# First-row-group probabilities of an attention/expert kernel: f16 halves and DMA transposes in place of f32 TensorE transposes

## The chip, the cores and the metric

The kernel runs on one core of a Trainium2 chip. The metric is the device time of that core in microseconds (us), the median of the runs shown.

## What is computed

Two blocks read the same normalised input `xn` and are joined by a gate. Cut to what matters:

```python
x = L0_attn_x                      # (2, 1024, 128) f32
xn = layernorm(x)
# attention: 16 heads of 64, causal
q, k, v = (einsum('ahe,bce->bach', W, xn) for W in (W_Q, W_K, W_V))
attn = softmax(where(causal, einsum('bach,baCh->bacC', k, q), -1e10) / sqrt(64))
z = einsum('bacC,baCh->bach', attn, v)
s = einsum('aeh,bach->bce', W_O, z)
# experts: 64 experts, top 3 per token, at most 64 tokens each
g = silu(ffn(xn, gate_w, gate_b, w1, b1, w2, b2))    # gelu(x w1 + b1) w2 + b2
return x + s * g
```

## The kernel before

**Iterations.** The heads are worked in eight pairs, one pair in an iteration `p`: `first` (p = 0), `second` (p = 1), five `mid` iterations (p = 2 to 6, one hardware loop), `last` (p = 7), and a short `end`. Each of the iterations 2 to 6 also does five pairs of experts.

**Items and steps.** An iteration has 32 steps. Step `s` computes the scores of item `t = s`: one 128-row tile `i` (0 to 7) of one batch `b` and one head `h` of the pair (`row_tile`: b = t // 16, i = (t % 16) // 2, h = t % 2). The causal row tile `i` has `i + 1` blocks of 128 columns. TensorE makes the scores in PSUM (`ps_s`, two buffers, L597 to L600), VectorE takes the row minimum (L1026), and ScalarE the exponentials into `probs` (L766, four slots, so item t + 4 reuses the slot of item t). Scores of item t wait for the exponentials of item t - 2.

**Transposes and PV.** In step s TensorE also transposes the blocks of item s - 2 in f32 into `ps_t` (L612). ScalarE copies them to `probsT` (L785) and, for the rows 4 to 7, VectorE copies the first four blocks (L1041). Four row tiles of both heads make a row group `g`: g = 0 is i = 0 to 3 (items 0 to 7 of batch 0, items 16 to 23 of batch 1), g = 1 is i = 4 to 7. When a group's transposes are done, the use `("pv", b, g)` multiplies `v_sb` by `probsT` in f32 (L661): head 0 fills the PSUM partitions 0 to 63, head 1 the partitions 64 to 127.

**Other uses.** Everything else on TensorE (projections `q`, `k`, `v`, row sums, `pv`, `out`, and the expert steps `tok`, `up`, `hidT`, `down`) takes one of the two banks `ps_m` in an order written out by hand, by step, in the table `MIDDLE`. The lines of it that the prediction uses:

```python
4: [("out", 1, 1), ("hidT", 0)],   11: [("k", 1, 0), ("k", 1, 1)],   15: [("pv", 0, 0)],
19: [("tok", 2), ("up", 1)],       20: [("down", 4)],               23: [("k", 0, 0), ("pv", 0, 1)],
26: [("rsum", 1, 0), ("k", 0, 1)], 27: [("pv", 1, 0)],
```

**The SyncE queue.** SyncE (SP) issues all direct transfers, in program order, and waits in that order. In a `mid` iteration: weights of the next pair (`load_heads`), `load_up(2)`; after `out` of step 4, `load_wo` (L351); after both `k` of batch 1 (step 11), `stack(1)`, twelve transfers (L359) that bring `q_hl`, `k_hh`, `k_ll` of batch 1 into the form that step 16 needs; `load_up(3)`; after `up` of expert pair 1 (step 19), `load_up(4)` (L364 to L368); then five times `results_out` (L482, L373, L376), each a store and four loads; then, after both `k` of batch 0 (step 26), `stack(0)`, whose data step 0 of the next iteration needs.

**GpSimd** sets constants at the start, scatters tokens into the experts' slots in `first` and `second` (L521), and gathers the results at the end (L530). In the `mid` iterations it does nothing.

Of the kernel before, what the change touches and what calls it, by code (L numbers as in the profile page):

```python
# [42 lines left out]
F16 = mybir.dt.float16  # L43
# [6 lines left out]
P = 128  # L50
# [28 lines left out]
def chunk_plan():  # L79

    number, n = {}, 0
    for t in range(ITEMS):
        for c in range(row_tile(t)[1] // GRP + 1):
            number[t, c] = n
            n += 1
    return number
# [46 lines left out]
CHUNK = chunk_plan()  # L133
PLAN = {kind: misc_plan(kind) for kind in KINDS}
CHUNKS = len(CHUNK)
# [7 lines left out]
assert CHUNKS % 2 == USES["mid"] % 2 == 0  # L143
# [16 lines left out]
def build(nc, x, wq, wk, wv, wo, gate_w, gate_b, w1, b1, w2, b2, out):  # L160
# [6 lines left out]
    with ExitStack() as ctx:  # L167
# [43 lines left out]
        z_sb = sb("z_sb", [P, 2, W4])  # L211
# [6 lines left out]
        tokT = sb("tokT", [P, 2, P])  # L218
        hid = sb("hid", [P, MID_FFN, HID])
        hidT = sb("hidT", [P, 2, HB, P])  # L220
        y_sb = sb("y_sb", [P, MID_FFN, D])
# [10 lines left out]
        from_slot = sb("from_slot", [P, TILES * K], U32)  # L232

# [45 lines left out]
        pool_chain = sem("pool_chain")  # L279

# [60 lines left out]
        def _(sp):  # L341
# [19 lines left out]

            def load_up(pair, e):
# [32 lines left out]
            def body(p, kind):  # L395
# [18 lines left out]
                if kind != "first":  # L414
                    out_made = number(misc(p, kind, ("out", 1, 1))[2] + 1)
                split = number(p + 1)
# [24 lines left out]
                if kind != "first":  # L441
                    sp.wait_ge(misc_ready, out_made)
                    load_wo(p)
                if kind == "last":
# [20 lines left out]
                for e in range(MID_FFN):  # L465
                    results_out(e)

# [24 lines left out]
        def _(pool):  # L492
# [25 lines left out]
            for t in range(TILES):  # L518
                for k in range(K):
# [3 lines left out]
                                            oob_is_err=False).then_inc(scattered, 16)  # L523

# [11 lines left out]
        def _(pe):  # L536
# [45 lines left out]
            def body(p, kind):  # L582
# [20 lines left out]
                def transposes(p, t):  # L603

                    b, i, h = row_tile(t)
                    pe.wait_ge(exp_ready, p * ITEMS + t + 1)
                    for c in range(i // GRP + 1):
                        n = CHUNK[t, c]
                        if not isinstance(p, int) or p or n >= 2:
                            pe.wait_ge(t_done[n % 2], p * (CHUNKS // 2) + n // 2)  # L610
                        for j in range(GRP * c, min(GRP * c + GRP, i + 1)):
                            last = pe.transpose(ps_t[n % 2][:, P * (j % GRP):P * (j % GRP) + P],  # L612
# [3 lines left out]
                def misc_use(use):  # L616
# [27 lines left out]
                    if what == "pv":  # L644
                        _, b, g = use
                        q = p - 1 if b and g else p
                        last_item = 2 * ROWS * b + 8 * g + 7

                        for m in (CHUNK[last_item, g], CHUNK[last_item, g] - 1):
                            pe.wait_ge(t_done[m % 2], q * (CHUNKS // 2) + m // 2 + 1)  # L650

# [5 lines left out]
                        tiles = GRP * (g + 1)  # L657
                        for j in range(tiles):
# [38 lines left out]
                for s in range(ITEMS):  # L697
                    if kind != "end":
                        scores(s)
                    if s < 2 and kind != "first":  # L700
                        transposes(p - 1, ITEMS - 2 + s)
                    if s >= 2 and kind != "end":
                        transposes(p, s - 2)
# [7 lines left out]
        def _(act):  # L711
# [42 lines left out]
            def body(p, kind):  # L754
                steps = PLAN[kind][0]

                def exponentials(t):
# [3 lines left out]
                    if t >= SLOTS:  # L761
                        act.wait_ge(t_ready, p * CHUNKS + CHUNK[t - SLOTS, row_tile(t - SLOTS)[1] // GRP] + 1)
                    elif kind != "first":
                        u = ITEMS + t - SLOTS
                        act.wait_ge(t_ready, (p - 1) * CHUNKS + CHUNK[u, 1] + 1)
# [4 lines left out]
                def chunk(p, t):  # L770

                    b, i, h = row_tile(t)
                    g = i // GRP
                    n = CHUNK[t, g]
# [8 lines left out]
                    act.wait_ge(t_ready, p * CHUNKS + n + 1)  # L783
                    m = i % GRP + 1
                    act.activation(probsT[g][:, h, GRP * g:i + 1, P * (i % GRP):P * (i % GRP) + P],  # L785
                                   ps_t[n % 2][:, 0:P * m].rearrange("p (a b) -> p a b", b=P),
                                   ACT.Copy).then_inc(t_done[n % 2], 1)
# [7 lines left out]
                def consume(use):  # L795
# [14 lines left out]
                    elif what == "rsum":  # L810
                        _, b, g = use

                        if (b, g) == (1, 0):
                            wait_misc_done(act, p, kind, ("pv", 0, 0))
                        elif (b, g) == (0, 1) and kind != "first":
                            wait_misc_done(act, p, kind, ("pv", 1, 1))
# [327 lines left out]
```

## Time and profile before

| | |
|---|---|
| median of 3 runs | 698.06 us (697.53 to 699.08) |
| span of the profiled execution | 696.7 us |
| busy: TensorE (PE), VectorE (DVE), ScalarE (ACT), GpSimd (POOL) | 90%, 64%, 63%, 14% |
| one `mid` iteration, PE start to start | 78.29 us |
| granted TensorE clock in the `mid` iterations | 1.00 of full |

The profiled execution is taken by its span, first to last instruction; its own time is not listed apart, and the median of the timed runs lies 1.4 us above the span. Times in the trace count from the start of the span. PE is the matmul side of TensorE, PEld its weight load, SPq the queue of transfers that SyncE issues; a matmul's shown length holds its pipeline, so what matmuls cost is read from one start to the next.

### The profile page before, as it was taken

What the parts mean: (1) busy time and instruction counts of PE and PEld (TensorE: products, weight loads), DVE (VectorE), ACT (ScalarE), POOL (GpSimd) and SP (SyncE); (2) the same over time, 40 slices, a digit from 0 to 9 for tenths busy, and PEclk for the clock granted to TensorE, in tenths of its full rate; (3) what the DMA queues carried; (4) which work ended last, traced back from release to release, by engine and by line L of the source; (5) the groups of instructions that cost most, each with busy time, mean ns of one, the idle gap of its engine ahead of it and who ended that gap; (6) DMA issues with size and microseconds to landing.
All of it is one profiled execution on the core that took longest, in us unless ns stands there. A gap on an engine that the chain in (4) does not pass through costs nothing.

```text
span 696.7 us, 15188 instructions
## 1 busy us (share of the span) xinstructions
PE 630.2 (90%) x4888; PEld 407.9 (59%) x4888; DVE 443.5 (64%) x834; ACT 435.8 (63%) x1032; POOL 100.1 (14%) x113
## 2 busy tenths in 40 slices
PE   3688998299999999999999999999999999998980
PEld 1555565155667756666667756666667756575540
DVE  7589574165756758475756758475756758466783
ACT  3365664256587656866587656866587756877540
POOL 2001777200000000000000000000000000017773
PEclk9699999589999999999999999999999999999995
DMA  3604140545650577145750477145750477126223
GB/s 98 205 1 99 38 119 16 149 102 172 169 177 18 129 217 212 60 115 149 191 174 18 125 231 197 57 121 145 191 172 21 124 230 189 45 82 180 52 54 83
DMA packets 66068, 85.82 MB, mean 123 GB/s; under 512 B 10280, under 2 KB 31164, under 8 KB 66032
## 3 DMA queue, kind: packets, MB, share of 16 engines
q1 hardware_dynamic: 62960, 80.84, 42.3%
q0 software_dynamic: 3072, 4.52, 2.6%
q8 instruction: 20, 0.33, 0.2%
q14 instruction: 16, 0.13, 0.1%
HBM read 53.54 MB, written 8.39 MB: 89 GB/s over the span
## 4 chain that ended last, share of the span: by engine, by line
PE 69%; POOL 12%; DVE 8%; issue 6%; DMA 2%; ACT 2%; POOLq 1%; SPq 0%; DVEq 0%; ACTq 0%
PE ps_t L612 14%; PE ps_m L661 14%; PE ps_s L597 8%; PE ps_s L598 7%; POOL slots_dram L521 6%; PE ps_m L680 5%; PE ps_m L693 5%; PE ps_m L554 4%; POOL w_sb L530 4%; PE ps_m L669 3%; PE ps_m L686 3%; PE ps_m L558 2%; POOL b_sb L530 2%; DVE row_min L1026 2%; PE ps_s L600 2%
## 5 line engine op out<-in xcount | busy, mean ns | idle before, releaser
L766 ACT ACTIVATE probs<-ps_s,row_min 128x128 f32<-128x128 f32 (+7 forms) x256 | 190.0, 742 | 221.0 <-DVE row_min L1026 218.7
L1026 DVE TENSOR_REDUCE row_min<-ps_s 128x1 f32<-128x128 f32 (+7 forms) x256 | 190.9, 754 | 58.8 <-PE ps_s L600 55.4
L612 PE MATMUL ps_t<-ident,probs 128*128 128x128 f32 x1152 | 177.9, 279 | 8.6 <-DVE probsT L1041 5.7
L612 PEld LDWEIGHTS ps_t<-ident,probs 128*128 128x128 f32 x1152 | 124.5, 142 | 32.0 <-issue 8.8
L597 PE MATMUL ps_s<-q_hl,k_hh 128*128 128x512 f16 (+3 forms) x384 | 127.7, 333 | 13.0 <-ACT probs L766 8.7
L661 PE MATMUL ps_m<-probsT,v_sb 128*64 128x512 f32 (+3 forms) x768 | 130.9, 490 | 0.3 <-ACT probsT L785 0.3
L598 PE MATMUL ps_s<-q_hl,k_ll 128*128 128x512 f16 (+3 forms) x384 | 121.8, 330 | 0.0
L785 ACT ACTIVATE probsT<-ps_t 128x128 f32<-128x128 f32 (+3 forms) x256 | 110.8, 433 | 2.6 <-PE ps_t L612 1.8
L530 POOL DMA_INDIRECT w_sb<-results_dram,from_slot x36 | 36.2, 1004 | 507.6 <-DMA results_dram<-y_sb 496.9
L661 PEld LDWEIGHTS ps_m<-probsT,v_sb 128*64 128x64 f32 x768 | 52.8, 137 | 77.6 <-issue 68.1
L1041 DVE COPY probsT<-ps_t 128x512 f32<-128x512 f32 x128 | 87.4, 683 | 6.2 <-PE ps_t L612 6.0
L901 DVE SCALAR_TENSOR_TENSOR parts<-ps_m,parts 128x512 f16<-128x512 f32 x64 | 42.1, 687 | 58.1 <-ACT parts L733 58.1
L597 PEld LDWEIGHTS ps_s<-q_hl,k_hh 128*128 128x128 f16 x384 | 38.3, 100 | 64.0 <-issue 24.0
L1070 DVE TENSOR_TENSOR z_sb<-ps_m,rec_rows 128x512 f32<-128x512 f32 x32 | 22.0, 689 | 64.4 <-PE ps_m L661 64.3
L600 PE MATMUL ps_s<-mask,ident_b 128*128 128x128 bf16 x256 | 56.8, 222 | 0.0
L521 POOL DMA_INDIRECT slots_dram<-xn,to_slot x48 | 46.8, 976 | 62.0 <-issue 62.0
L554 PE MATMUL ps_m<-xT_hl,w_hl 128*128 128x512 f16 x192 | 50.9, 395 | 2.1 <-DVE parts L901 1.3
L766 ACT ACTIVATION_READ_ACCUMULATOR probs<-ps_s,row_min 128x1 f32 x256 | 50.8, 198 | 0.0
L598 PEld LDWEIGHTS ps_s<-q_hl,k_ll 128*128 128x128 f16 x384 | 38.1, 99 | 20.8 <-issue 1.1
L733 ACT ACTIVATE parts<-ps_m 128x512 f16<-128x512 f32 x64 | 36.2, 604 | 4.8 <-PE ps_m L554 4.6
L669 PE MATMUL ps_m<-w_o,z_sb 128*128 128x128 f32 x256 | 34.4, 279 | 2.3 <-issue 2.3
L669 PEld LDWEIGHTS ps_m<-w_o,z_sb 128*128 128x128 f32 x256 | 30.9, 192 | 7.4 <-DVE tokT L1083 4.9
(94 smaller groups left out, 585.2 us busy)
## 6 DMA issues: line engine op xcount, KB each, us to landing
w_sb<-w_in SPq DMA_DIRECT2D x32, 512.0 KB, 3.7
w_sb<-w_in SPq DMA_DIRECT2D x64, 256.0 KB, 2.9
q_hl<-parts SPq DMA_DIRECT2D x64, 128.0 KB
k_hh<-parts SPq DMA_DIRECT2D x64, 128.0 KB
k_ll<-parts SPq DMA_DIRECT2D x64, 128.0 KB
b_sb<-b_in SPq DMA_DIRECT2D x64, 128.0 KB, 3.7
slots_dram<-w_sb SPq DMA_DIRECT2D x4, 512.0 KB, 4.1
tok<-slots_dram SPq DMA_DIRECT2D x32, 64.0 KB, 2.0
```

Of the source, the lines that this page charges most:

```text
L521: pool.indirect_dma_start(slots, bass.IndirectOffsetOnAxis(ap=to_slot[:, n:n + 1], axis=0), xn[:, t, :], None, bounds_check=E * CAP - 1, o ...
L530: pool.indirect_dma_start(gathered[t // GRP][:, t % GRP, k, :], None, results, bass.IndirectOffsetOnAxis(ap=from_slot[:, n:n + 1], axis=0) ...
L554: last = pe.matmul(ps_m[bank][:, :], w, x[:, at:at + W4], start=(m == 0), stop=(m == 2))
L597: pe.matmul(o, k_hh[b][:, h, rows], q_hl[b][:, h, cols], start=True, stop=False)
L598: last = pe.matmul(o, k_ll[b][:, h, rows], q_hl[b][:, h, cols], start=False, stop=not has_diagonal)
L612: last = pe.transpose(ps_t[n % 2][:, P * (j % GRP):P * (j % GRP) + P], probs[:, t % SLOTS, P * j:P * j + P], ident[:, :])
L661: last = pe.matmul(o[DH * h:DH * h + DH, off:W4], v_sb[b][:, j, DH * h:DH * h + DH], probsT[g][:, h, j, off:W4], start=(j == 0), stop=(j = ...
L669: last = pe.matmul(o[:, P * i:P * i + P], z_sb[:, g, P * i:P * i + P], w_o[:, :], start=True, stop=True)
L766: act.activation(probs[:, t % SLOTS, 0:n], ps_s[t % 2][:, 0:n], ACT.Exp, bias=row_min[:, t % 4:t % 4 + 1], scale=-1.0, accum_out=row_sum[: ...
L785: act.activation(probsT[g][:, h, GRP * g:i + 1, P * (i % GRP):P * (i % GRP) + P], ps_t[n % 2][:, 0:P * m].rearrange("p (a b) -> p a b", b= ...
L1026: dve.tensor_reduce(row_min[:, t % 4:t % 4 + 1], ps_s[t % 2][:, 0:P * (i + 1)], AX_X, ALU.min).then_inc(min_ready, 1)
L1041: dve.tensor_copy(probsT[1][:, h, 0:GRP, P * (i % GRP):P * (i % GRP) + P], ps_t[n % 2][:, :].rearrange("p (a b) -> p a b", b=P)).then_inc( ...
```

## The change

In the five `mid` iterations alone, the items with i < 4 (`CROSS_ITEMS`: 0 to 7 and 16 to 23) are "crossed":

- GpSimd splits each such item's `probs` into two f16 halves (the rounded value, and the rest), and the first four tiles of `v_sb` of each batch as well.
- SyncE issues two transposing DMAs an item, one a half, from `halves` (four slots) to `probsT_hl`, which lies in the memory of `probsT[0]`. Items 0 to 7 are put behind `load_wo`, items 16 to 23 between the last `results_out` and `stack(0)`.
- GpSimd waits, before it splits an item, until the transposing DMAs of the item four before it in the list have landed. ScalarE waits, before the exponentials of item t + 4 reuse the slot of a crossed item t, for GpSimd's split of t.
- TensorE and ScalarE leave out those items' transposes and copies, and the PV of g = 0 becomes three f16 products (v high by p high, v low by p high, v high by p low).
- To make room, `z_sb` shares the memory of `rec_rows`, and `tokT`, `hidT` and `y_sb` that of `xn`.

The counting of chunks and banks is rewritten to leave the crossed items out; the rest is as it was.

```diff
+CROSSED = ("mid",)
+CROSS_ITEMS = [t for t in range(ITEMS) if row_tile(t)[1] < GRP]
+CROSS_AT = {t: n for n, t in enumerate(CROSS_ITEMS)}
+CROSS_SLOTS = 4
...
+            def cross(p, t):
+                b, i, h = row_tile(t)
+                n, at = P * (i + 1), CROSS_AT[t]
+                sp.wait_ge(halves_ready, sp.snap(sp.to_reg((p - FIRST_MID) * 16 + at + 1)))
+                sp.sem_inc(may_cross, 1)
+                for half in range(2):
+                    sp.dma_start_transpose(probsT_hl[:, h, half, 0:i + 1, P * i:P * i + P],
+                                           halves[:, at % CROSS_SLOTS, half, 0:n]).then_inc(
+                                               crossed_in[at % CROSS_SLOTS], 16)
...
                 if kind != "first":
                     sp.wait_ge(misc_ready, out_made)
                     load_wo(p)
+                if kind in CROSSED:
+                    sp.wait_ge(misc_ready, pv_before)
+                    for t in CROSS_ITEMS[:8]:
+                        cross(p, t)
...
                 for e in range(MID_FFN):
                     results_out(e)
+                if kind in CROSSED:
+                    sp.wait_ge(misc_ready, pv_half)
+                    for t in CROSS_ITEMS[8:]:
+                        cross(p, t)
...
+            def split_probs(p, t, n):
+                b, i, h = row_tile(t)
+                cols, at = P * (i + 1), CROSS_AT[t]
+                slot = at % CROSS_SLOTS
+                pool.wait_ge(exp_ready, p * ITEMS + t + 1)
+                pool.wait_ge(crossed_in[slot], (p - FIRST_MID) * 128 + 32 * (at // CROSS_SLOTS) + 16)
+                pool.sem_inc(may_split, 1)
+                whole = probs[:, t % SLOTS, 0:cols]
+                pool.tensor_copy(halves[:, slot, 0, 0:cols], whole).then_inc(halves_chain, 1)
+                pool.wait_ge(halves_chain, (p - FIRST_MID) * LINKS + n)
+                pool.tensor_tensor(halves[:, slot, 1, 0:cols], whole, halves[:, slot, 0, 0:cols],
+                                   ALU.subtract).then_inc(halves_ready, 1)
...
+                        if cross:
+                            for j in range(GRP):
+                                for m, (of_v, of_p) in enumerate(((0, 0), (1, 0), (0, 1))):
+                                    for h in range(2):
+                                        last = pe.matmul(o[DH * h:DH * h + DH, P * j:W4],
+                                                         v_hl[b][:, of_v, j, DH * h:DH * h + DH],
+                                                         probsT_hl[:, h, of_p, j, P * j:W4],
+                                                         start=(j == m == 0), stop=(j == GRP - 1 and m == 2))
+                            return last
...
                     act.wait_ge(min_ready, p * ITEMS + t + 1)
+                    if crossed(kind, t - SLOTS):
+                        act.wait_ge(halves_ready, (p - FIRST_MID) * len(CROSS_ITEMS) + CROSS_AT[t - SLOTS] + 1)
```

On SyncE's queue, in the `mid` loop, between the last loads of `results_out` (w_sb and b_sb are the expert weights) and `stack(0)`, there stood before:

```order
L373 DMA w_sb<-w_in 128x512
L376 ISA
L376 DMA b_sb<-b_in 64x128
L359 DMA q_hl<-parts 64x1024 x4
L359 DMA k_hh<-parts 64x1024 x4
L359 DMA k_ll<-parts 64x1024 x4
```

and now, at the same place:

```order
L435 DMA b_sb<-b_in 64x128
L414 ISA
L417 DMA_TRANSPOSE probsT<-halves 128x1x128 x2
...
L417 DMA_TRANSPOSE probsT<-halves 128x4x128 x2
L414 ISA
L417 DMA_TRANSPOSE probsT<-halves 128x4x128 x2
L407 DMA q_hl<-parts 64x1024 x4
L407 DMA k_hh<-parts 64x1024 x4
L407 DMA k_ll<-parts 64x1024 x4
```

Sixteen transposing DMAs, of one to four blocks each, have moved in ahead of `stack(0)`, and they stand behind all 25 transfers of `results_out`.

On TensorE, around step 27 of the `mid` loop (the transposes of item 25, then the PV of batch 1, g = 0), there stood before:

```order
L612 MATMUL ps_t<-ident,probs 128x128 x5
L620 REGISTER_ALU
L661 MATMUL ps_m<-probsT,v_sb 64x512 x2
L661 MATMUL ps_m<-probsT,v_sb 64x384 x2
L661 MATMUL ps_m<-probsT,v_sb 64x256 x2
L661 MATMUL ps_m<-probsT,v_sb 64x128 x2
```

and now (L763 and L764 belong to the waits for the landed DMAs and for `v_hl`):

```order
L725 MATMUL ps_t<-ident,probs 128x128 x5
L733 REGISTER_ALU
L763 REGISTER_ALU
L764 REGISTER_ALU
L780 MATMUL ps_m<-probsT,v_hl 64x512 x6
L780 MATMUL ps_m<-probsT,v_hl 64x384 x6
L780 MATMUL ps_m<-probsT,v_hl 64x256 x6
L780 MATMUL ps_m<-probsT,v_hl 64x128 x6
```

Eight f32 products have become 24 f16 products of the same widths, and they wait for the DMAs of items 16 to 23 where they waited for ScalarE's copies.

## Rows read from the trace of the kernel before

**Rows 1.** The page, busy time of each engine
```profile
PE 630.2 (90%) x4888; PEld 407.9 (59%) x4888; DVE 443.5 (64%) x834; ACT 435.8 (63%) x1032; POOL 100.1 (14%) x113
```
**Rows 2.** Stretches of one mid iteration each: busy us, clock, DMA share
```profile
core 0: us, PE busy (x) PEld busy (x) DVE busy (x) ACT busy (x) POOL busy (x), PEclk, DMA share, GB/s
274.40:352.70 78.30, 78.30 (x618) 50.83 (x616) 50.22 (x85) 54.23 (x130) 0.00 (x0) 1.00 0.52 141
...
509.20:587.50 78.30, 78.30 (x618) 50.83 (x615) 50.22 (x85) 54.23 (x130) 0.00 (x0) 1.00 0.50 140
```
**Rows 3.** Timeline of PE, iteration p = 3: start, length, line
```profile
274.41 0.22 PE L597 MATMUL ps_s<-q_hl,k_hh 128*128 128x128 f16 x1
...
313.60 0.23 PE L597 MATMUL ps_s<-q_hl,k_hh 128*128 128x128 f16 x1
...
335.78 0.38 PE L597 MATMUL ps_s<-q_hl,k_hh 128*128 128x512 f16 x1
...
339.47 2.38 PE L661 MATMUL ps_m<-probsT,v_sb 128*64 128x512 f32 x16
...
352.70 0.22 PE L597 MATMUL ps_s<-q_hl,k_hh 128*128 128x128 f16 x1
```
**Rows 4.** Timeline of SyncE's queue, the same iteration
```profile
286.01 0.34 SPq L351 DMA_DIRECT2D w_o<-wo_in  x1
302.24 2.42 SPq L359 DMA_DIRECT2D q_hl<-parts  x4
...
307.28 2.53 SPq L359 DMA_DIRECT2D k_ll<-parts  x4
...
320.70 0.34 SPq L364 DMA_DIRECT2D tok<-slots_dram  x1
...
323.31 0.37 SPq L482 DMA_DIRECT2D results_dram<-y_sb  x1
...
338.05 0.47 SPq L376 DMA_DIRECT2D b_sb<-b_in  x1
340.61 2.41 SPq L359 DMA_DIRECT2D q_hl<-parts  x4
```
**Rows 5.** Timeline of PE, p = 3: prices of single forms
```profile
288.06 0.38 PE L597 MATMUL ps_s<-q_hl,k_hh 128*128 128x512 f16 x1
288.28 0.38 PE L598 MATMUL ps_s<-q_hl,k_ll 128*128 128x512 f16 x1
...
311.30 2.37 PE L661 MATMUL ps_m<-probsT,v_sb 128*64 128x512 f32 x16
...
313.78 1.04 PE L612 MATMUL ps_t<-ident,probs 128*128 128x128 f32 x8
314.66 1.06 PE L669 MATMUL ps_m<-w_o,z_sb 128*128 128x128 f32 x8
315.56 0.83 PE L558 MATMUL ps_m<-w_hl,xT_hl 128*128 128x128 f16 x12
```
**Rows 6.** Timeline of ACT: exponentials of item 24 in p = 3
```profile
333.15 0.79 ACT L766 ACTIVATE probs<-ps_s,row_min 128x640 f32<-128x640 f32 x1 [4.44 <-DVE row_min L1026]
```
**Rows 7.** Groups of instructions on POOL: count, busy us, mean ns
```profile
L521 POOL DMA_INDIRECT slots_dram<-xn,to_slot x48 | 46.8, 976 | 62.0 <-issue 62.0
...
L514 POOL MEMSET s_acc<- 128x2048 f32 x1 | 1.8, 1806 | 12.9 <-DVE xn L894 12.9
...
L505 POOL TENSOR_SCALAR_AFFINE_SELECT ident<-ident 128x128 f32<-128x128 f32 x1 | 0.3, 282 | 0.2 <-POOL iota_e L502 0.2
```
**Rows 8.** DMA issues: count, KB, median us to landing
```profile
results_dram<-y_sb SPq DMA_DIRECT2D x32, 64.0 KB, 2.3
...
w_o<-wo_in SPq DMA_DIRECT2D x8, 64.0 KB, 1.9
```
**Rows 9.** PE after a long wait in `second`, timeline
```profile
122.22 0.61 PE L612 MATMUL ps_t<-ident,probs 128*128 128x128 f32 x4
134.81 0.45 PE L676 MATMUL ps_m<-ident,tok 128*128 128x128 f32 x1 [11.98 <-DMA b_sb<-b_in]
```
**Rows 10.** Stretches of that wait and of the work behind it
```profile
122.83:134.81 11.98, 0.00 (x1) 0.03 (x2) 0.52 (x2) 2.04 (x5) 3.85 (x4) 0.50 0.37 112
134.81:143.31 8.50, 7.33 (x30) 4.87 (x31) 3.55 (x6) 2.53 (x6) 0.00 (x0) 0.50 0.60 161
143.31:160.00 16.69, 15.33 (x121) 10.10 (x120) 11.82 (x18) 10.44 (x23) 0.00 (x0) 1.00 0.57 146
```

More of the change, by code:

```diff
@@ L142, with chunk_number, chunk_in_bank @@
 BEFORE["end"] = BEFORE["last"] + USES["last"]
-assert CHUNKS % 2 == USES["mid"] % 2 == 0
+assert all(n % 2 == 0 for n in CHUNKS.values()) and USES["mid"] % 2 == 0
+CHUNKS_BEFORE = {"first": 0, "second": CHUNKS["first"]}
+CHUNKS_BEFORE["mid"] = CHUNKS_BEFORE["second"] + CHUNKS["second"]
+CHUNKS_BEFORE["last"] = CHUNKS_BEFORE["mid"] + MIDS * CHUNKS["mid"]
+CHUNKS_BEFORE["end"] = CHUNKS_BEFORE["last"] + CHUNKS["last"]
+PV_LEFT = USES["mid"] - PLAN["mid"][1]["pv", 1, 0]
+assert PV_LEFT == USES["second"] - PLAN["second"][1]["pv", 1, 0]
+def chunk_number(p, kind, t, c):
+    if t < 0:
+        n = CHUNKS_BEFORE[kind] + (2 * t if kind != "first" else 0) + c
+    else:
+        n = CHUNKS_BEFORE[kind] + CHUNK[kind][t, c]
+    return n if kind != "mid" else n + (p - FIRST_MID) * CHUNKS["mid"]
+def chunk_in_bank(p, kind, t, c, back=0):
+    n = chunk_number(FIRST_MID, kind, t, c) - back
+    return n % 2, n // 2 if kind != "mid" else n // 2 + (p - FIRST_MID) * (CHUNKS["mid"] // 2)
 GELUS = {"mid": {2: range(MID_FFN)}, "last": {2: range(MID_FFN), 9: (5, 6)}}
@@ L279, in build @@
         pool_chain = sem("pool_chain")
+        halves_chain = sem("halves_chain")
+        halves_ready = sem("halves_ready")
+        v_halves = sem("v_halves")
+        may_split = sem("may_split")
+        may_cross = sem("may_cross")
+        crossed_in = [sem(f"crossed_in{i}") for i in range(CROSS_SLOTS)]
         w_in = sem("w_in")
@@ L645, in misc_use @@
                         _, b, g = use
[L646 to L650, printed above, removed]
+                        last_item = 2 * ROWS * b + 8 * g + 7 - (ITEMS if b and g else 0)
+                        cross = g == 0 and kind in CROSSED
+                        if cross:
+                            for slot in range(CROSS_SLOTS):
+                                pe.wait_ge(crossed_in[slot], (p - FIRST_MID) * 128 + 64 * (b + 1) + 16)
+                            pe.wait_ge(v_halves, (p - FIRST_MID) * B + b + 1)
+                        else:
+                            for back in range(2):
+                                bank, before = chunk_in_bank(p, kind, last_item, g, back)
+                                pe.wait_ge(t_done[bank], before + 1)
                         for i in range(2):
@@ L699, in body @@
                         scores(s)
[L700 to L703, printed above, removed]
+                    if (s >= 2 or kind != "first") and (s < 2 or kind != "end"):
+                        transposes(s - 2)
                     for use in steps.get(s, ()):
```

115 lines of the change are left out of this document (76 added, 39 removed).

## The prediction

> **What bounds the kernel now.** I read the page's engine shares first: PE is busy 90% of the span, no other engine over 64% [rows 1]. Then the stretches: a mid iteration takes 78.3 us, PE is busy in all of it, at the full clock, while ACT has 54 us of work and the 16 DMA engines are half used [rows 2]. So in the five iterations that the change touches PE is the bound, and work taken from it is worth its full time if nothing new makes PE wait. What could make it wait is read from the queue of transfers, since the change puts 32 DMAs an iteration on it. There [rows 4] SP is idle between `w_o` at 286.01 and `stack(1)` at 302.24, but from `load_up(4)` at 320.70 it issues without a pause until 338.52 (338.05 + 0.47), and `stack(0)` follows at 340.61. I set all this beside PE's own marks in the same iteration [rows 3]: step 0 at 274.41, step 16 at 313.60, step 26 at 335.78, the PV of batch 1 (step 27) at 339.47, the next step 0 at 352.70.
>
> **What PE saves.** Forty f32 transposes an iteration go (twice 1+1+2+2+3+3+4+4). Eight take 0.88 us from start to start of what follows (313.78 to 314.66), so 0.11 each: 4.4 us. The f32 PV of g = 0 takes 2.30 us (311.30 to 313.60) for eight products, shown as 16 matmuls [rows 3, 5]. Full-width f32 products with 128 columns cost 0.90 / 8 = 0.11 us a matmul (314.66 to 315.56); at that rate the 5,120 columns of the 16 would take 4.5 us. They take half, so the 64-wide products of the two heads run side by side. The new ones have 7,680 columns in all; f16 goes at 0.22 us for 512 (288.06 to 288.28). Side by side that is 1.6 us, one after another 3.3. No f16 product with 64 outputs is in the trace; I take 1.75, nearer to the paired f32 row whose shape it shares: a gain of 0.55 each, and a loss of 1.0 at the other end. In all PE has 4.4 + 1.1 = 5.5 us less an iteration, 27 us in five, if nothing waits. ScalarE's copies go too, but ACT had 24 us to spare, so they count nothing.
>
> **What GpSimd adds.** It is free in these iterations [rows 2]. No copy or subtraction of its own is in the trace. A memset writes 2,048 columns in 1.81 us, 0.88 ns each; a select reads and writes 128 in 0.28, 2.2 ns each [rows 7]. Split between these, an item of four blocks costs 0.9 to 2.3 us for both operations; I take 1.7, and 1.3 for three blocks, since the subtraction reads two operands. Items 20 to 23 then cost 6 us (3.2 to 7.9).
>
> **What the queue adds, first half.** Items 0 to 7 stand behind `w_o`. SP was idle there for 16.2 us less the 0.3 of the issue; PE is about 2 us earlier by step 11, so some 14 us are left, and `stack(1)` had slack: its last issue ends at 309.81, plus a landing of 2 us, against step 16 at 313.60 [rows 3, 4], 1.8 us. Sixteen transposing DMAs fit at up to 1.0 us each. Cost nothing; above that, every microsecond is on the path. Item 7's exponentials and splits are done before SP gets to them.
>
> **What the queue adds, second half.** This is the term that decides. The DMAs of item 16 cannot be issued before SP has finished `results_out`. GpSimd's item 20 waits for item 16's landing (four slots), the exponentials of item 24 wait for GpSimd's item 20, and the scores of step 26 wait for the exponentials of item 24. Behind those stand all of ACT's and PE's work. The PV at step 27 waits for all sixteen DMAs to land.
>
> Worked out from step 0 of an iteration:
> - to `load_up(4)`: 320.70 - 274.41 = 46.3, less what PE saves up to step 19 (22 transposes, 2.45, and one PV, 0.55): 43.3.
> - SP's unbroken stretch 320.70 to 338.52: 17.8. It is issue time, so PE's gain does not shorten it. Sum 61.1; call this point T0. PE comes to step 26 by then: 335.78 - 338.52, less two more microseconds of transposes, is 4.8 before T0.
> - from T0 to the start of the PV. Price of a transposing DMA at issue: none is in the trace. Below stand the stack transfers, four in 2.42 to 2.53, 0.62 each [rows 4]; above GpSimd's indirect DMA, 0.98 [rows 7]. I take 0.95: the new DMA is cut into many pieces on its way out, as the indirect one is and the plain one is not. Sixteen are 15.2 us, plus a landing of 2.3 (1.9 to 2.3 for small ones, [rows 8]): 17.5. The other chain (item 16's pair 1.9, landing 2.3, GpSimd 6.0, item 23's pair 1.9, landing 2.3 = 14.4) lies below it. Low end: 16 x 0.62 + 2.0 = 11.9; with plain rows throughout not less.
> - PV and steps 28 to 31: 352.70 - 339.47 = 13.2, less 0.55: 12.7. `stack(0)`, 7.6 us of issue and 2 of landing behind the last transposing DMA, is earlier than that by 5 us, so it costs nothing here.
> - the clock. PE waits from T0 - 4.8 until the exponentials of item 24, about T0 + 1.9 + 2.3 + 1.3 + 0.8 = T0 + 6.3: 11 us. In `second` a wait of 12 us [rows 9] put the clock at 0.50 (1.2 GHz), and it stayed there for the next 8.5 us of work before the full 2.4 GHz came back [rows 10]. Half of 8.5 is 4.2 lost at most; part of it falls ahead of the second wait, at the PV, and is hidden. I take 3 (0 to 4.2).
>
> New iteration: 61.1 + 17.5 + 12.7 + 3 = 94.3, against 78.3: 16.0 more. Five: 80 us. On the span of 696.7 that is 776.7; the median of the runs lies 1.4 above the span, so **778 us**.
>
> In the Trainium skill, "DMA: Bandwidth & Descriptors", the section "Latency and other measured facts" has a transposing DMA at 261 GB/s effective; by it the 1.3 MB of one half iteration would move in 5 us, under any issue time above, and with the plain issue price the sum would be that of the cheap rival below, 750. The same page's "Rules for kernel authors" say that transfers under 64 KB pay mostly overhead, which speaks against 32 of them of 32 to 128 KB; no row here has such a DMA, so neither is borne out yet.
>
> **The rivals.**
> - *Transposing DMAs as cheap as plain ones, the same mechanism*: 61.1 + 11.9 + 12.7 + 3 = 88.7, 10.4 more each, 750; with the clock's cost hidden too 735. For it: they leave from the same queue by hardware. Against it: a rearranging transfer has more pieces.
> - *Transposing DMAs much dearer* (bound by the DMA engines or by an issue that grows with the blocks): at 1.3 us each the second half is 23.1 and the first overruns its 16 us by 5: 94.3 + 5.6 + 5 = 105 each, 831. At 1.9 us it would be over 900. For it: 40 blocks a half, each of rows of only 256 bytes; against it: half of the DMA time is free [rows 2].
> - *The f16 products don't pair*: 1.5 us more for each of ten, 15 us: 793.
> - *Faster*: the second crossing isn't late, PE stays the bound, and the 27 us come: 671. It decides at one point: item 16's DMAs would have to be issued 6 us before PE comes to step 26, so at T0 - 11. SP is then in its second `results_out`. It would need those 25 issues to take 11 us less than they do, and nothing in the change touches them.
> - *The gain and the wait cancel*: the transposing DMAs would have to add at most 4.5 us from T0 to the PV, less than the low ends of one pair's issue, a landing and four splits at memset speed (0.6 x 2 + 2.0 + 3.2).
>
> **Chances.** The forecast's case, prices between the two rows, 0.60 (755 to 795 with unpaired products in it); cheap 0.17; dear 0.18; no change 0.02; faster 0.03. The range reaches from the floor (fast DMAs and an unseen clock loss, 735, and some for faster GpSimd) to the dear case at 1.4 us: 730 to 845. Within 0.2% counts as the same, as that is what a measurement of this kernel can tell. Faster 0.03, same 0.02, slower 0.95.
>
> **What would show it.** In the profile after: the mid iteration's start to start near 94 us; a PE wait of about 11 us before step 26's scores, put down to ACT, and ACT's to POOL, and POOL's to a DMA into `probsT`; the exponentials of item 24, which now start 5 us before T0 (333.15, [rows 6]), some 5 us behind it; a second wait before the f16 PV of batch 1, none before that of batch 0; clock 0.50 for parts of each iteration; 16 transposing issues in about 15 us; the f16 PV at 1.75 us; no wait before step 16. I am wrong if item 24's exponentials don't move behind the end of `results_out`, or if the issue price lies outside 0.6 to 1.4 us.

## The result, and the profile after

| | before | after |
|---|---|---|
| median of the runs | 697.79 us (696.98 to 699.08, 4 runs) | 842.34 us (842.1 to 843.3, 4 runs) |
| ratio | | 1.2072 (95% interval 1.2055 to 1.2088) |
| span of the profiled execution | 696.7 us | 840.7 us |
| mid iteration, step 0 to step 0 | 78.28 us, all five | 111.20, 106.05, 105.92, 105.87, 105.85 us |

The change makes the kernel 144.6 us slower: 778 was forecast, and 842 lies in the range of 730 to 845, 3 us under its upper end. The first part, up to iteration 2, ends at 196.1 us in both, and from step 0 of the last iteration to the end it is 109.2 us before and 109.7 after. So nearly all of it lies in the five mid iterations: 32.9 + 4 x 27.6 = 143.5.

The page of the changed kernel, busy time of each engine and the chain that ended last, by engine and by line:

```profile
PE 640.2 (76%) x4768; PEld 408.5 (49%) x4768; DVE 443.1 (53%) x834; ACT 412.9 (49%) x952; POOL 219.2 (26%) x293
...
PE 31%; SPq 26%; POOL 12%; issue 11%; DMA 8%; DVE 8%; ACT 3%; POOLq 1%; ACTq 0%; DVEq 0%
SPq L417 13%; PE ps_t L725 6%; PE ps_m L788 5%; DMA probsT<-halves 5%; POOL slots_dram L591 5%; SPq L407 4%; POOL w_sb L641 3%; SPq L435 3%; PE ps_s L708 3%; SPq L432 3%; PE ps_m L807 3%; PE ps_s L709 3%; PE ps_m L796 2%; PE ps_m L780 2%; PE ps_m L820 2%
```

PE has fallen from 90% to 76% of the span [rows 1], although its busy time has grown by 10 us with 120 matmuls fewer: it ran some of them at half clock. The costliest line of the chain is now L417, the transposing DMAs.

What PE waited for in iteration p = 3, longest first (total us, times, longest):

```profile
PE ps_m L780 <- DMA probsT<-halves: 10.5, 1, 10.5
PE ps_s L708 <- ACT probs L891: 10.3, 2, 10.0
PE ps_s L708 <- DMA k_ll<-parts: 3.5, 1, 3.5
PE ps_m L820 <- DVE parts L1026: 1.1, 2, 0.8
```

Two of the waits were forecast. The third, 3.5 us for `stack(1)` at step 16, was not. SyncE's queue in the same iteration (start, length, line), which answers to [rows 4]:

```profile
318.78 0.34 SPq L399 DMA_DIRECT2D w_o<-wo_in  x1
319.40 21.32 SPq L417 DMA_TRANSPOSE probsT<-halves  x16
340.83 2.45 SPq L407 DMA_DIRECT2D q_hl<-parts  x4
...
357.27 0.34 SPq L423 DMA_DIRECT2D tok<-slots_dram  x1
...
374.53 0.47 SPq L435 DMA_DIRECT2D b_sb<-b_in  x1
375.25 21.35 SPq L417 DMA_TRANSPOSE probsT<-halves  x16
396.92 2.41 SPq L407 DMA_DIRECT2D q_hl<-parts  x4
```

Both crossings take 21.3 us for sixteen DMAs, 1.33 each. The first begins where it was expected and ends in `stack(1)`'s place. PE in the same iteration, the rows that answer to [rows 3]: step 0, step 16, step 26, the PV of batch 1, the next step 0.

```profile
307.29 0.22 PE L708 MATMUL ps_s<-q_hl,k_hh 128*128 128x128 f16 x1
...
344.98 1.82 PE L780 MATMUL ps_m<-probsT,v_hl 128*64 128x512 f16 x24
350.26 0.23 PE L708 MATMUL ps_s<-q_hl,k_hh 128*128 128x128 f16 x1 [3.46 <-DMA k_ll<-parts]
...
381.47 0.61 PE L708 MATMUL ps_s<-q_hl,k_hh 128*128 128x512 f16 x1 [10.01 <-ACT probs L891]
...
398.16 3.41 PE L780 MATMUL ps_m<-probsT,v_hl 128*64 128x512 f16 x24 [10.45 <-DMA probsT<-halves]
...
413.33 0.22 PE L708 MATMUL ps_s<-q_hl,k_hh 128*128 128x128 f16 x1
```

Who was waited for behind step 26, on ACT (the exponentials of item 24) and on POOL (the split of item 20):

```profile
380.53 0.79 ACT L891 ACTIVATE probs<-ps_s,row_min 128x640 f32<-128x640 f32 x1 [16.36 <-POOL halves L621]
```

```profile
379.00 0.50 POOL L619 CAST halves<-probs 128x384 f16<-128x384 f32 x1 [20.37 <-DMA probsT<-halves]
...
386.95 0.61 POOL L619 CAST halves<-probs 128x512 f16<-128x512 f32 x1 [0.82 <-DMA probsT<-halves]
387.64 1.15 POOL L621 TENSOR_TENSOR halves<-probs,halves 128x512 f16<-128x512 f32 x1
```

From bottom to top this is the forecast chain: item 16's DMAs leave at 375.25, item 20 is split at 379.00, item 24's exponentials run at 380.53, step 26 starts at 381.47. An item of four blocks takes GpSimd 0.61 + 1.15 us.

The clock, in stretches of the same iteration (columns as in [rows 2]; the eighth figure, behind POOL, is PEclk):

```profile
376.00:386.50 10.50, 5.03 (x19) 3.24 (x20) 1.56 (x2) 2.63 (x6) 4.60 (x6) 0.51 0.22 50
390.00:403.00 13.00, 4.84 (x29) 2.79 (x30) 1.17 (x2) 1.15 (x3) 0.00 (x0) 0.50 0.60 132
404.00:413.00 9.00, 9.00 (x72) 5.85 (x71) 7.87 (x12) 5.36 (x11) 0.00 (x0) 1.00 0.52 148
```

PE works in part of the first two at 0.50 (1.2 GHz), after its waits, and has 2.4 GHz again from 404. In the first mid iteration the wait at step 16 is longer, 4.24 us, and there the clock falls behind that wait too:

```profile
240.00:250.00 10.00, 9.42 (x64) 8.03 (x66) 4.27 (x10) 5.15 (x14) 2.25 (x6) 0.68 0.26 84
```

Steps 16 and 17 take 6.90 us there, against 4.11 in p = 3, where the wait before them was 3.46.

### The profile page after: what moved, and what is told of

It is laid out like the page before. It is cut to its first block, busy times and chain, and to the rows that moved or that the text cites. A ratio compares the mean times of both kernels' runs of the same rounds, so it can differ in the third digit from the quotient of the medians.

```text
span 840.7 us, 15538 instructions
## 1 busy us (share of the span) xinstructions
PE 640.2 (76%) x4768; PEld 408.5 (49%) x4768; DVE 443.1 (53%) x834; ACT 412.9 (49%) x952; POOL 219.2 (26%) x293
## 4 chain that ended last, share of the span: by engine, by line
PE 31%; SPq 26%; POOL 12%; issue 11%; DMA 8%; DVE 8%; ACT 3%; POOLq 1%; ACTq 0%; DVEq 0%
SPq L417 13%; PE ps_t L725 6%; PE ps_m L788 5%; DMA probsT<-halves 5%; POOL slots_dram L591 5%; SPq L407 4%; POOL w_sb L641 3%; SPq L435 3%; PE ps_s L708 3%; SPq L432 3%; PE ps_m L807 3%; PE ps_s L709 3%; PE ps_m L796 2%; PE ps_m L780 2%; PE ps_m L820 2%
## 5 line engine op out<-in xcount | busy, mean ns | idle before, releaser
L725 PE MATMUL ps_t<-ident,probs 128*128 128x128 f32 x952 | 149.6, 288 | 11.6 <-ACT probsT L912 5.5
L725 PEld LDWEIGHTS ps_t<-ident,probs 128*128 128x128 f32 x952 | 108.6, 148 | 33.0 <-ACT probsT L912 12.4
L788 PE MATMUL ps_m<-probsT,v_sb 128*64 128x512 f32 (+3 forms) x608 | 107.2, 503 | 0.7 <-ACT probsT L912 0.3
L619 POOL CAST halves<-probs 128x128 f16<-128x128 f32 (+3 forms) x80 | 37.7, 472 | 234.5 <-DMA probsT<-halves 151.8
L1195 DVE TENSOR_TENSOR rec_rows<-ps_m,rec_rows 128x512 f32<-128x512 f32 x32 | 22.1, 690 | 120.3 <-PE ps_m L788 60.8
L912 ACT ACTIVATE probsT<-ps_t 128x128 f32<-128x128 f32 (+3 forms) x176 | 75.9, 431 | 5.1 <-PE ps_t L725 4.2
L788 PEld LDWEIGHTS ps_m<-probsT,v_sb 128*64 128x64 f32 x608 | 44.3, 137 | 64.0 <-issue 57.5
L780 PE MATMUL ps_m<-probsT,v_hl 128*64 128x512 f16 (+3 forms) x240 | 26.2, 387 | 52.2 <-DMA probsT<-halves 52.2
L621 POOL TENSOR_TENSOR halves<-probs,halves 128x128 f16<-128x128 f32 (+3 forms) x80 | 63.4, 793 | 6.4
L605 POOL CAST v_hl<-v_sb 128x512 f16<-128x512 f32 x10 | 6.1, 611 | 218.8 <-ACT v_sb L862 218.8
```

Of the source, the lines that this page charges most:

```text
L621: pool.tensor_tensor(halves[:, slot, 1, 0:cols], whole, halves[:, slot, 0, 0:cols], ALU.subtract).then_inc(halves_ready, 1)
L725: last = pe.transpose(ps_t[bank][:, P * (j % GRP):P * (j % GRP) + P], probs[:, t % SLOTS, P * j:P * j + P], ident[:, :])
L788: last = pe.matmul(o[DH * h:DH * h + DH, off:W4], v_sb[b][:, j, DH * h:DH * h + DH], probsT[g][:, h, j, off:W4], start=(j == 0), stop=(j = ...
```

## The experiments

Each was timed beside the kernel before on the same chip; its median there was 699.3 us for "One DMA an item", "No transposing DMAs", "Another order" and "Both", 697.6 for "Fitted again" and 698.1 for the other four. Iteration times are from PE's step 0 to the next step 0.

**One DMA an item.** The two halves of an item lie interleaved, and one transposing DMA brings both; 16 in place of 32, with the same bytes.

```diff
-        halves = sb("halves", [P, CROSS_SLOTS, 2, W4], F16)
+        halves = sb("halves", [P, CROSS_SLOTS, GRP, 2, P], F16)
...
-                for half in range(2):
-                    sp.dma_start_transpose(probsT_hl[:, h, half, 0:i + 1, P * i:P * i + P],
-                                           halves[:, at % CROSS_SLOTS, half, 0:n]).then_inc(
-                                               crossed_in[at % CROSS_SLOTS], 16)
+                sp.dma_start_transpose(
+                    probsT_hl[:, h, 0:i + 1, :, P * i:P * i + P].rearrange("p j s c -> p (j s) c"),
+                    halves[:, at % CROSS_SLOTS, 0:i + 1, :, :].rearrange("p j s c -> p (j s c)")).then_inc(
+                        crossed_in[at % CROSS_SLOTS], 16)
```

> Both halves of an item go in one transposing DMA (blocks of high and low half side by side in the source), so 16 of them an iteration instead of 32, the same bytes, in the same places of the queue. Theory A, a flat issue price of about 1.33 us a transposing DMA: the eight of a half take 10.7 us, the first half is hidden again (16 us of room), the second is held by the chain landing, split, landing (about 14 us from the end of results_out to the PV); iteration 43.3 + 18.0 + 14 + 15.4 = 91 us, time about 760. Rival B, the price goes with blocks or bytes: each DMA takes 2.6 us to issue, iteration about 105, time 835 to 845.

Measured: 756.15 us, ratio 1.0804 (1.0786 to 1.0822), iterations of 89.2 to 90.9. The second crossing on SyncE's queue, and what PE then waits for:

```profile
349.51 11.28 SPq L416 DMA_TRANSPOSE probsT<-halves  x8
361.12 2.42 SPq L407 DMA_DIRECT2D q_hl<-parts  x4
```

```profile
354.49 0.61 PE L708 MATMUL ps_s<-q_hl,k_hh 128*128 128x512 f16 x1 [8.75 <-ACT probs L891]
363.13 1.82 PE L780 MATMUL ps_m<-probsT,v_hl 128*64 128x512 f16 x24 [3.32 <-DMA probsT<-halves]
```

Eight take 11.28 us, 1.41 each, with two to eight blocks in one, against 1.33 with one to four. The price is per DMA, hardly per block: rival B is refuted, and theory A, at 91 us an iteration and about 760, comes within 2 us and 4. The wait at step 16 is gone, the one at step 27 has fallen from 10.45 to 3.32.

**A plain DMA in place of the transposing one.** The price of the form alone, with all 32 in place.

```diff
-                    sp.dma_start_transpose(probsT_hl[:, h, half, 0:i + 1, P * i:P * i + P],
-                                           halves[:, at % CROSS_SLOTS, half, 0:n]).then_inc(
+                    sp.dma_start(probsT_hl[:, h, half, 0:i + 1, P * i:P * i + P],
+                                           halves[:, at % CROSS_SLOTS, half, 0:n].rearrange("p (j c) -> p j c", c=P)).then_inc(
```

> The changed kernel with each of the 32 transposing DMAs replaced by a plain one of the same bytes, in the same place of the queue, so the blocks are not transposed (its output is not the reference's). Theory A (the cost is the issue time of the transposing form, 1.33 us, against 0.62 for a plain one): the second half is 16 x 0.7 = 11.4 us shorter, the first half fits into SyncE's free time and gives its 6.7 us back in part: 88 to 91 us an iteration, 750 to 767 us. Theory B (it is the number of DMAs or their place ahead of the landing waits, whatever their form; or small pieces of 256 bytes make the plain ones as slow): over 100 an iteration, over 810.

Measured: 756.43 us, ratio 1.0838 (1.0813 to 1.0862), iterations of 89.3 to 89.6, one of 90.9. The two kernels' DMAs into `probsT` as groups (issue of one in ns, least, median, greatest; then the landing), first the changed kernel in p = 3, then this one from 300 to 400 us:

```profile
L417 SPq DMA_TRANSPOSE probsT<-halves x32: 1093/1199/1272, 319.4 to 395.3; - x32
...
DMA to landing us min/median/max: 2.2/2.4/2.5
```

```profile
L417 SPq DMA_DIRECT2D probsT<-halves x46: 464/600/641, 300.1 to 398.9; - x46
...
DMA to landing us min/median/max: 1.7/2.1/2.4
```

And its second crossing on SyncE's queue:

```profile
349.62 11.59 SPq L417 DMA_DIRECT2D probsT<-halves  x16
```

The issue of a transposing DMA takes SyncE twice as long, 1.2 us against 0.6 (1.33 against 0.72 from start to start); the transfer itself takes 2.4 against 2.1. Two routes to the same relief, half the DMAs or about half the price of each, give 756.2 and 756.4 us, 57 and 58 over the kernel before: it is SyncE's issue time that costs, not the work of transposing. The Trainium skill, "Advanced Engine Details and Errata", section "X-Bar Transpose (TRN2)", has transposing DMAs as fast as regular ones on this chip; the landing times nearly agree, the issue times do not, and here the issue decides.

**One batch alone.** Only the first crossing, and only the second.

```diff
+CROSS_B = (0,)
-CROSS_ITEMS = [t for t in range(ITEMS) if row_tile(t)[1] < GRP]
+CROSS_ITEMS = [t for t in range(ITEMS) if row_tile(t)[1] < GRP and row_tile(t)[0] in CROSS_B]
```

> Only items 0 to 7 (batch 0, the first half of an iteration) are crossed; batch 1 goes as before the change. Theory A (a transposing DMA takes 1.33 us to issue, so sixteen take 21.3 where SyncE had 16 us free, and stack(1) is late): the first half costs what it costs in the changed kernel, 49.98 to load_up(4) against 46.3 before, 3.7 us an iteration, and nothing is lost behind it: a mid iteration of 82, 698 + 5 x 3.7 = about 717 us; PE waits before step 16 for stack(1) and nowhere before step 27. Theory B (the first half is hidden, as the prediction had it, and all the loss comes from the second crossing): a mid iteration at or under 78, 685 to 697.

Measured: 726.06 us, ratio 1.0391 (1.0363 to 1.0419), iterations of 86.5, 84.9, 83.5, 82.0, 83.8. In the second the wait before step 16 is the same as in the changed kernel:

```profile
326.19 0.28 PE L709 MATMUL ps_s<-q_hl,k_hh 128*128 128x128 f16 x1 [3.48 <-DMA k_ll<-parts]
```

The first half is not hidden: 28 us by itself. The shortest iteration is theory A's 82; the others are above it, the third by the 1.42 us that step 16 takes longer (4.04 for 2.62) at half clock behind the wait. Theory A had not counted that, and lies 9 us too low. Theory B is refuted.

With `CROSS_B = (1,)`:

> Only items 16 to 23 (batch 1, the second half) are crossed; batch 0 goes as before the change. Theory A (the two halves add up): to load_up(4) 46.3 as before, then 17.98, 22.91 and 15.17 as measured in the changed kernel: a mid iteration of 102.3, 24 more than before, 698 + 120 = about 818 us, with PE at half clock for parts of each iteration. Theory B (part of the second half's wait is there only because the first half pushes SyncE's queue back, or because its clock has not recovered): under 98 an iteration, under 797.

Measured: 820.28 us, ratio 1.1746 (1.1722 to 1.177), iterations of 102.1 to 102.4, the first 103.7. PE waits 10.20 us at step 26 and 10.40 at step 27:

```profile
370.49 0.61 PE L709 MATMUL ps_s<-q_hl,k_hh 128*128 128x512 f16 x1 [10.20 <-ACT probs L892]
387.13 3.41 PE L781 MATMUL ps_m<-probsT,v_hl 128*64 128x512 f16 x24 [10.40 <-DMA probsT<-halves]
```

This is theory A: 102.3 an iteration was forecast, and the total lies 2 us over it. The second half costs 24 us an iteration with no help from the first, 122.2 in all. The two halves by themselves sum to 150.2, against 144.6 for both together.

**No transposing DMAs.** GpSimd splits as in the change and ScalarE waits for it, but nothing is transposed; the PV multiplies another f16 buffer of the same shape, so what the attention gives is not the reference's.

```diff
-                    for t in CROSS_ITEMS[:8]:
-                        cross(p, t)
+                    pass
...
-                                                         probsT_hl[:, h, of_p, j, P * j:W4],
+                                                         xT_hl[:, of_p, P * j:W4],
```

> The changed kernel without its transposing DMAs and the waits for them; the f16 products stream another f16 tensor in their place, so those products are not the probabilities'. GpSimd's splits and their waits stay. Theory A: all of the loss comes from those DMAs, and what is left is PE's 5.5 us less an iteration: about 671. Rival D, the f16 products or GpSimd's work (its own time, or VectorE held up by it) take part of the gain: 680 to 698, or above.

Measured: 686.84 us, ratio 0.9813 (0.9797 to 0.983), iterations of 75.8. Of 5.5 us an iteration, 2.5 arrive, and the total lies in rival D's range. Set beside the kernel before step by step, PE is 0.68 us ahead after step 10, 1.15 after step 15 and 2.47 at the end. In the kernel before, the same view of a mid iteration is empty; here PE has these waits in one (total us, times, longest):

```profile
PE ps_m L662 <- DVE parts L1022: 0.4, 1, 0.4
PE ps_m L816 <- DVE parts L1022: 0.4, 1, 0.4
PE ps_m L816 <- DVE xn L1204: 0.3, 1, 0.3
PE ps_s L705 <- ACT probs L887: 0.2, 1, 0.2
PE ps_m L776 <- issue: 0.2, 1, 0.2
PE ps_m L792 <- DVE xn L1204: 0.2, 1, 0.2
```

The matmuls of the expert steps and projections wait for results of ScalarE and VectorE, and before the change a transpose stood in that time. Taking it out leaves a gap. These rows hold 1.7 us; the rest of the missing 3 is not itemised. The gain is missing ahead of `load_up(4)` too, which SyncE reaches 45.05 us after step 0, where the prediction had 43.3:

```profile
272.54 0.22 PE L705 MATMUL ps_s<-q_hl,k_hh 128*128 128x128 f16 x1
```

```profile
317.59 0.34 SPq L423 DMA_DIRECT2D tok<-slots_dram  x1
```

The last iteration of the profiled execution is 4 us longer than before (113.2 from its step 0 to the end, 109.2 before), with 1.9 us in a wait for an expert bias. That execution took 691.05 us, the longest of the four; the other three took 685.3 to 687.6, and the median lies 12.5 us under the kernel before, which is what five iterations of 75.8 bring. So the 4 us are not a cost of every execution.

**Another order.** With two DMAs an item, the second crossing is spread: items 16 to 19 between `load_up(3)` and `load_up(4)`, 20 and 21 behind `load_up(4)`, 22 and 23 behind the second `results_out`, and `stack(0)` ahead of the last two `results_out`.

```diff
                     for e in (3, 4):
                         sp.wait_ge(*up_done[e - 3])
                         load_up(first_pair + e, e)
+                        if e == 3 and kind in CROSSED:
+                            sp.wait_ge(misc_ready, pv_half)
+                            for t in CROSS_ITEMS[8:12]:
+                                cross(p, t)
+                if kind in CROSSED:
+                    for t in CROSS_ITEMS[12:14]:
+                        cross(p, t)
-                for e in range(MID_FFN):
+                for e in range(MID_FFN if kind not in CROSSED else 3):
                     results_out(e)
-                if kind in CROSSED:
-                    sp.wait_ge(misc_ready, pv_half)
-                    for t in CROSS_ITEMS[8:]:
-                        cross(p, t)
+                    if e == 1 and kind in CROSSED:
+                        for t in CROSS_ITEMS[14:]:
+                            cross(p, t)
...
                 stack(0)
+                if kind in CROSSED:
+                    for e in (3, 4):
+                        results_out(e)
```

> All 32 transposing DMAs stay, but those of items 16 to 23 are issued as the items get ready: four items ahead of load_up(4), two behind it, two behind the second results_out, and stack(0) goes ahead of the last two results_out. Theory A: no wait for the end of results_out any more, but SyncE's queue has 45.0 us of other issues an iteration and 32 x 1.33 = 42.6 of these, 87.6 in all, and is the bound: iteration 88 us or a little more, time 745 to 760. Rival C, only the place behind results_out was wrong: PE is the bound again, iteration about 73, time 671 to 685.

Measured: 784.27 us, ratio 1.1225 (1.1193 to 1.1258), iterations of 92.2 to 96.4. What PE waited for in the second:

```profile
PE ps_m L791 <- DMA probsT<-halves: 9.2, 1, 9.2
PE ps_s L719 <- DMA k_ll<-parts: 3.5, 1, 3.5
```

The wait at step 26 has gone, as the order was to bring about; the late `stack(1)` and a wait at the PV remain. It lies 24 us above theory A's range, which had no room for the first half. With 32 DMAs SyncE has 32 x 1.33 = 42.6 us to issue on top of some 45 for everything else, 87.6 in all, and an iteration can't be shorter than that, in whatever order they stand.

**Both.** One transposing DMA an item, and this order.

> One transposing DMA an item, and the order of the queue of the run before last. Theory A: SyncE's queue has 45.0 + 16 x 1.33 = 66 us of issue an iteration, under PE's 73, and no transposing DMA is late: 671 to 680, faster than both kernels. Rival B (price by blocks): the queue holds 88 us again, 745 or more.

Measured: 704.92 us, ratio 1.0083 (1.0061 to 1.0105), iterations of 77.3 (the first 79.6, one 77.7). Neither theory: most mid iterations are 1 us under before, with one wait for a DMA left, at the PV of batch 1, and the last iteration pays more than that back, where the loads for tok(5) now stand behind two `results_out`:

```profile
339.06 1.82 PE L791 MATMUL ps_m<-probsT,v_hl 128*64 128x512 f16 x24 [1.77 <-DMA probsT<-halves]
...
593.58 0.45 PE L814 MATMUL ps_m<-ident,tok 128*128 128x128 f32 x1 [6.79 <-DMA b_sb<-b_in]
```

**Both, fitted.** Items 22 and 23 one `results_out` earlier, and the last two `results_out` later (against the run before).

```diff
-                    if e == 1 and kind in CROSSED:
+                    if e == 0 and kind in CROSSED:
                         for t in CROSS_ITEMS[14:]:
                             cross(p, t)
...
+                if own:
+                    for e in (0, 1):
+                        sp.wait_ge(*up_done[3 + e])
+                        load_up(first_pair + MID_FFN + e, e)
+                        if e == 0 and kind in CROSSED:
+                            results_out(3)
+                if kind in CROSSED:
+                    results_out(4)
+                    for e in (3, 4):
+                        sp.wait_ge(y_stored[e], stores)
+                    sp.sem_inc(y_clear, 1)
```

> One transposing DMA an item and the spread order, mended where that run lost time: items 22 and 23 go out one results_out earlier, and the loads for the first two expert pairs of the next iteration stand ahead of the last two results_out, which move behind them (the y buffers 3 and 4 get a wait of their own on VectorE). Theory A (the run with both edits lost 1.24 us an iteration at step 27 for a DMA of item 23, and 8.3 us in the last iteration for tok(5), and nothing else): a mid iteration of 76.1, the last iteration back to 3 us or less over before, 690 to 694 us, a ratio of 0.987 to 0.992. Theory B (SyncE's queue is full, and what is moved only makes another transfer late): 698 or more.

Measured: 706.65 us, ratio 1.0111 (1.0071 to 1.0151), iterations of 76.7, 80.3, 78.6, 78.3, 78.0. As in theory B, other transfers were late in their place. The wait for the y stores held SyncE for up to 2 us at the start of each iteration, so the first crossing began later, item 4's split with it, and the exponentials that reuse its slot:

```profile
375.45 0.79 ACT L906 ACTIVATE probs<-ps_s,row_min 128x640 f32<-128x640 f32 x1 [3.88 <-POOL halves L636]
```

```profile
376.38 0.39 PE L723 MATMUL ps_s<-q_hl,k_hh 128*128 128x512 f16 x1 [2.19 <-ACT probs L906]
...
599.03 0.45 PE L818 MATMUL ps_m<-ident,tok 128*128 128x128 f32 x1 [5.02 <-DMA b_sb<-b_in]
```

The second row is tok(6) of the last iteration, whose load had come behind a `results_out`. The wait at the PV was gone (3.58 us for step 27, 4.95 in the run before).

**Fitted again.** Both loads ahead of the last two `results_out`, and the wait for the y stores moved from SyncE to VectorE (against the run before).

```diff
                 if own:
                     for e in (0, 1):
                         sp.wait_ge(*up_done[3 + e])
                         load_up(first_pair + MID_FFN + e, e)
-                        if e == 0 and kind in CROSSED:
-                            results_out(3)
                 if kind in CROSSED:
-                    results_out(4)
                     for e in (3, 4):
-                        sp.wait_ge(y_stored[e], stores)
-                    sp.sem_inc(y_clear, 1)
+                        results_out(e)
...
+                        elif e in (3, 4):
+                            dve.wait_ge(y_stored[e], 16 * (p - 1))
```

> As the run before (one transposing DMA an item, items 22 and 23 one results_out earlier, the last two results_out behind stack(0)), with two changes read from its trace: SyncE no longer waits for the y stores 3 and 4 before it loads the next heads (VectorE waits for them itself), and both loads for expert pairs 0 and 1 stand ahead of the last two results_out. Theory A (that run lost 2.4 us an iteration at steps 9 to 11 because the wait for the stores put the first crossing 2.5 us later, and 5.8 us in the last iteration because tok(5) and tok(6) came behind a results_out): a mid iteration of 75.9, about the 75.8 of the kernel without transposing DMAs, the last iteration 3 to 5 over before: 689 to 693 us, a ratio of 0.987 to 0.993. Theory B (another transfer is late in their place): a mid iteration at or over 77.3, 698 us or more.

Measured: 695.67 us (692.44 to 697.58, 12 runs), ratio 0.9972 (0.9959 to 0.9985), iterations of 77.3, 77.6, 76.6, 76.7, 76.6. It is 1.9 us faster than the kernel before and 147 faster than the changed one, but 3 us above theory A's range of 689 to 693. The last iteration is 3.3 over before, as expected (112.5 to the end against 109.2), and the mid iterations bring 6.7 in all (391.4 to 384.8) where 12 were expected. The f16 PV of batch 1 waits for no DMA any more:

```profile
337.53 1.82 PE L791 MATMUL ps_m<-probsT,v_hl 128*64 128x512 f16 x24 [0.40 <-issue]
339.29 0.39 PE L719 MATMUL ps_s<-q_hl,k_hh 128*128 128x512 f16 x1
```

## Why the prediction was right, and where it failed

- **PE is the bound before; what decides is SyncE's queue.** Right, and shown from both sides: with the transposing DMAs out the kernel is 1.9% faster, with their issue halved it is 8% slower, and as it is 21% slower.
- **The chain behind the second crossing.** Right in its place and its order: item 16's DMAs at T0, item 20's split, item 24's exponentials, step 26. T0 came 17.98 us after `load_up(4)` (17.8 forecast), and item 24's exponentials 5.3 behind T0 (5 forecast). Shown by crossing batch 1 alone.
- **From T0 to the PV: 17.5 forecast, 22.91 measured.** This is the step that failed: "I take 0.95", for the price of a transposing DMA at issue. It is 1.33. Neither neighbour resembled it, the stack transfers at 0.62 or GpSimd's indirect one at 0.98; the true price lay above both, so the bound from above did not bound it. The reason given, that the DMA is cut into pieces, did not lead to the price either: with twice the blocks in one it is 1.41. The term costs 5.4 us an iteration here, 27 of the missing 64, and the same price costs about as much again in the first half, next. The plain form in its place tests the rest of the sum: the forecast's cheap rival, at 0.62 a DMA, gave 88.7 an iteration, and 89.3 were measured, with 0.72 a DMA.
- **The first half costs nothing up to 1.0 us a DMA.** The condition was right, and it was not met. Sixteen took 21.3 us where 16 were free; `stack(1)` starts 33.5 us after step 0 where it was 27.8 [rows 3, 4], and PE waits for it. To `load_up(4)` it took 49.98 where 43.3 were forecast, 6.7 more, or 33 of the missing 64. The prediction's rule gives 5.3 for that price; without the transposing DMAs it is 45.05, so 4.9 are the crossing's and 1.8 are gain of PE that did not arrive. Below this wait lies a smaller one that the forecast had passed over: the chain of step 26 exists at steps 10 and 11 too, where the exponentials of item 10 wait 1.67 us for GpSimd, and GpSimd for the landing of the first crossing. In the changed kernel it costs nothing of its own, since step 16 waits for SyncE anyway. By itself the first half costs 28 us. The first mid iteration is 5.3 longer than the others. Its wait at step 16 is 4.24 in place of 3.46, and steps 16 and 17 behind it take 2.8 more, at a clock of 0.68; the remaining 1.7 is not followed. The prediction had no term for the clock in the first half, since it saw no wait there.
- **PE saves 5.5 us an iteration.** The work is gone, and the rate was right: the f16 products run side by side, 24 in 1.76 us from start to start (1.75 forecast). But 2.5 arrive where nothing else is in the way. The row "busy 78.30 of 78.30" [rows 2] does not say that PE's matmuls are the only limit at every place; at steps 4 to 11 and 23 the results of ScalarE and VectorE are due just as the transposes end. In the changed kernel 1.8 of the missing 3 count, those ahead of `load_up(4)`. And even without any transposing DMA the kernel took 687, not the 671 of the faster rival.
- **GpSimd 1.7 us for four blocks, 1.3 for three.** 1.77 and, 0.50 + 0.91, 1.41.
- **The clock costs 3.** From the PV to the next step 0 it took 15.17, and 12.67 in the last run, which has no such wait (337.53 to 350.20): 2.5 us.
- **The rivals.** The forecast's own case, 755 to 795 with a chance of 0.60, did not happen; the time lies in the range only because its upper end was set by the dear case at 1.4 us. That is the rival that came, at its figure of 1.3 us: 105 an iteration and 831 were forecast for it with a chance of 0.18, 105.9 and 842 came. Of the 11 us between, 10 are the first iteration's 5.3 and 0.9 in each of the five. Its grounds are not what the runs show: the issue does not grow with the blocks (1.41 us for twice as many), and the DMA engines were busy for 0.22 of the time in the stretch from 376.0 to 386.5.

In one sum: at 1.33 a DMA the prediction's own terms give 61.1 + 21.3 + 2.3 + 12.7 + 3 + 5.3 of overrun = 105.7, against 106.0 in p = 3. Part of this closeness is errors that cancel: to `load_up(4)` it took 1.4 us more than in this sum, from T0 to the PV 0.7 less, and behind it 0.5 less.

The prediction left open whether a rule from "DMA: Bandwidth & Descriptors" of the Trainium skill would show, that transfers under 64 KB pay mostly overhead ("Rules for kernel authors"). The runs agree that most of the price is overhead: 1.41 us for the pair in one DMA against 2 x 1.33 in two, and 86 us of the kernel's time. They show no change at 64 KB: one to four blocks are 32 to 128 KB, two to eight are 64 to 256 KB, and the price is nearly the same throughout. The rate of 261 GB/s on that page ("Latency and other measured facts") never came to bear, since sixteen DMAs carried their 1.3 MB in 21.3 us, a quarter of that rate.

## What to carry to other kernels

Before work moves from a busy engine to DMAs, add up the issue time on the queue that will carry them, per DMA and not per byte, and set it against that queue's free time and against what stands behind it; a form that no row shows is to be priced with an upper bound well above the nearest rows. Merge small transfers first, then order them by when their data is due: those two edits took this one from 21% slower to 0.8% slower, and fitting the order twice to what the traces showed made it 0.3% faster. And work taken from an engine that looks fully busy is worth at most its time: read each place for a wait that the removed work had filled.

## What the runs showed of the hardware

- A transposing DMA from SBUF to SBUF holds SyncE for 1.33 us from start to start (median issue 1.20) with one to four blocks of 128 x 128 f16, and for 1.41 with two to eight; a plain one of the same pieces for 0.72 (0.60). It lands in 2.4 us (median), the plain one in 2.1.
- GpSimd takes 0.61 us to cast 128 x 512 from f32 to f16 and 1.16 for a subtraction of the same size.
- The 64-wide f16 products of the two heads run side by side: 24 with 7,680 columns in 1.76 us from start to start at 2.4 GHz, where at 0.22 us for 512 columns they would take 3.3 one after another; and in 3.34 at 1.2 GHz.
- PE's granted clock fell behind waits of 10 us (0.50), and behind the wait of 4.24 us at step 16 (0.68 over 10 us), but not behind the one of 3.46 in the next iteration of the same run. With batch 0 alone it was 0.50 behind a wait of 3.48 us in one iteration and 1.00 behind one of 3.46 in another.
